# Slot stores moved into the next turn with two under way, row factors and the factor for v moved up, an expert number kept in its register

## The chip, the cores and the metric

One core of a Trainium2 chip runs the whole program. It has TensorE (PE, matrix products), VectorE (DVE), ScalarE (ACT), GpSimd (POOL) and SyncE (SP, which issues most of the DMAs), each with a queue of its own that it works off in order; they wait for each other through semaphores. The metric is the time of one execution on the device, in microseconds. Three runs of the kernel before have a median of 1376.44 us (1376.25 to 1381.25).

## The reference

The input is x, 8 batches of 1024 rows of 256 numbers. Each row is normalised (layer norm, no scale or bias), and two branches read the result xn; the output is x plus both branches, and the second branch contains xn once more.

```
xn  = layernorm(x)
Q, K, V = heads(xn @ W + b)                       # 16 heads of 16
Qp, Kp  = relu((Q or K) / its norm @ projection) + 0.1   # 64 features
att = (Qp @ (Kp^T V)) / (Qp . sum(Kp))            # per batch and head
y1  = att @ Wo + bo
p   = softmax(xn @ router^T); the 2 best of 8 experts, weights renormalised
slot of a pair = rank among the pairs of its expert; ranks of 2561 and more fall out
y2  = sum over the 2 experts of  silu(xn @ w1[e]) @ w2[e] * weight  + xn
out = x + y1 + y2
```

The rank runs over all 8192 rows in order, so the expert part can begin only when the last batch has its slots.

## The kernel before

The kernel has two stages. The attention stage goes through the eight batches in turns; turn b finishes the attention of batch b and prepares batch b+1 (its normalised rows, its q, k and v, its norms, its first key features). Turns 0 to 6 are called "body"; turn 7, "tail", prepares nothing but works out the table of tiles for the second stage. Matrix products are done as three passes over 16-bit halves (high x high, high x low, low x high), and much of the work of ScalarE, VectorE and GpSimd is to split values into such halves. The expert stage goes through 71 tiles of 256 or 128 rows: gather the rows, turn them by a DMA transpose, first layer (`hidden`), silu, split, second layer (`expert_out`), scale, and add into the output with an accumulating DMA.

Nothing plans the order of the work; it is written out by hand, one list of calls for each engine and turn (`pe_turn`, `act_turn`, `dve_turn`, `pool_turn`, `sp_turn`).

Where the change touches this:

- *Slots.* VectorE's `choose` (L1287 on) finds the two experts of each row, TensorE counts ranks, and `place` (L1312) works out the slot number of each of the 2 x 1024 pairs and a record (row number, weight); it ends at L1332 with `slots_ready`. GpSimd's `scatter` (L1064) then sends them to a table in device memory: 16 indirect DMAs of 128 records of 8 bytes (L1073). In the body it holds the sixth store until the fifth q/k product of the next batch is there, and the eleventh until the second output product (`out1`) is. All stores count on one semaphore, `meta_stored`; `place` waits for the stores of the turn before, since slots and records have one buffer.
- *GpSimd's queue in a turn:* `x_low` twice (low halves of the normalised rows, L1030), `scatter`, `norm_refine` (14 small operations at L1057 to L1062, Newton steps for the norms of the second half of the batch, from VectorE's guess at L1192), `v_total` (three additions, L1035, L1037, L1039).
- *VectorE's queue at a turn's end:* drain of the first two output products (L1396), `v_over_norm` of the first half, `row_sums`, `norms` of the second half (it ends with the guess), drain of the last two output products, `w_low` (L1247, low half of a piece of expert 0's weights, turns 0 to 3 only), `row_factors` (L1218: 15 small dependent operations, an inverse square root for the layer norm of batch b+2; turns 0 to 5), `v_over_norm` of the second half (L1282 to L1284; it needs the refined norms and gives TensorE the v rows for its last key-value sums, L801). The next turn begins with `choose` and `normalise_rows` (L1233), and then the copy of the key-value bank (L1406).
- *TensorE's queue at a turn's end:* second o transpose (L844), squares (L746), two v products (L737), `k_features` of group 0 (L773, 48 matmuls), the last two output products (L858), two v products, `k_features` of the groups 1 to 3 with the key-value sums (L801) between them. In turn 7 the attention products (L832) follow with transposes and output products; SyncE stores these and then begins the transposes of the expert stage (L453).
- *Expert number.* `hidden` and `expert_out` both read the expert of their tile from a table into a register (L949, L967).
- *End of the stores.* Before the expert stage GpSimd waits for all 128 stores (L1133), loads the first four pieces of the table (L1142) and gathers the first rows (L1150).

Of the kernel before, what the change touches and what calls it, by code (L numbers as in the profile page):

```python
# [11 lines left out]
P = 128  # L12
# [5 lines left out]
NT = S // P  # L18
# [137 lines left out]
def moe_attention(nc, x, Wq, bq, Wk, bk, Wv, bv, Wo, bo, proj_t, router_t, w1, w2, out):  # L156
# [6 lines left out]
    with ExitStack() as ctx:  # L163
# [112 lines left out]
        slot_i = view([2, NT], I32)  # L276
        rec = view([2, NT, 2], I32)
# [65 lines left out]
        meta_stored = sem("meta_stored")  # L343
# [603 lines left out]
        def hidden(pe, t, u, first):  # L947

            e = pe.value_load(tab[0:1, 0, bass.ds(t, 1)], min_val=0, max_val=E - 1)  # L949
            hold(pe, w_lo, e * 4 + 4)  # L950
            pe.wait_ge(rows_turned[t % XT], ring(t))
            n = blocks(t) * P
            for j in range(4):
                if not first:
                    pe.wait_ge(mh_silu, t * 4 + j - 3)
                for i2 in range(2):
                    c = 2 * j + i2
                    for i, (wl, xl) in enumerate(PASSES):
                        for k in range(KC):
                            mm = nc.tensor.matmul(  # L960
                                big[j][:, i2 * n:(i2 + 1) * n],
                                we[:, bass.ds(e * EXPERT + (k * 2048 + wl * 1024 + c * P), P)],
                                moe_xT[t % XT][:, xl * KC + k, 0:n], start=(i == 0 and k == 0), stop=(i == 2 and k == KC - 1))
                mm.then_inc(mh_filled, 1)

        def expert_out(pe, t, u, first):
            e = pe.value_load(tab[0:1, 0, bass.ds(t, 1)], min_val=0, max_val=E - 1)  # L967
# [14 lines left out]
        def _(pe):  # L982
# [30 lines left out]
            def group(g, first=False, last=False):  # L1013
                for u in range(LASTG if last else GRP):
                    t = g * GRP + u
                    hidden(pe, t, u, first and u == 0)
                    if not (first and u == 0):
                        expert_out(pe, t - 1, u - 1 + GRP, first and u <= 2)

            group(0, first=True)  # L1020
            for g in range(1, NG - 1):
                group(g)
            group(NG - 1, last=True)
            expert_out(pe, MT - 1, LASTG - 1, False)


# [37 lines left out]
        def scatter(pool, b, phase):  # L1064

            pool.wait_ge(slots_ready, b + 1)
            for n in range(TOPK * NT):
                k, t = n // NT, n % NT
                if phase == "body" and n == 5:
                    pool.wait_ge(qk_filled, (b + 1) * QK_USES + 5)  # L1070
                if phase == "body" and n == 10:
                    pool.wait_ge(attn_filled, nth("attn", "out1", b))
                nc.gpsimd.indirect_dma_start(meta, bass.IndirectOffsetOnAxis(slot_i[:, k, t:t + 1], 0),  # L1073
                                             rec[:, k, t, :], None).then_inc(meta_stored, 16)

        def pool_turn(pool, b, phase):
            if phase == "tail":
                scatter(pool, b, phase)
# [3 lines left out]
            scatter(pool, b, phase)  # L1082
            norm_refine(pool, b + 1, 1)
            v_total(pool, b + 1)

        @block.gpsimd
        def _(pool):
# [45 lines left out]
            pool.wait_ge(meta_stored, 16 * TOPK * NT * B)  # L1133
# [178 lines left out]
        def place(dve, b, first):  # L1312
# [13 lines left out]
            if not first:  # L1326
                dve.wait_ge(meta_stored, b * 16 * TOPK * NT)
            cha.step(v.tensor_copy(rec[:, :, :, 0], tok_f[:, :].unsqueeze(1).broadcast_to([P, TOPK, NT])))
            cha.step(v.tensor_copy(rec[:, :, :, 1].bitcast(F32), gate))
            cha.link(v.tensor_copy(slot_i, slot))  # L1330
# [68 lines left out]
        def dve_turn(dve, b, phase, first=False):  # L1399
# [39 lines left out]
            if body:  # L1439
# [3 lines left out]
                norms(dve, phase, b + 1, 1)  # L1443
            out_drain(dve, phase, b, 1, first)
            if b < 4:
                w_low(dve, 0, b)
            if body:
                if b + 2 < B:
                    row_factors(dve, b + 2)
                v_over_norm(dve, b + 1, 1, chp)  # L1450
# [179 lines left out]
```

## Time and profile before

| what | value |
|---|---|
| median of three runs | 1376.44 us |
| the profiled execution | 1379.23 us |
| its span | 1377.6 us |
| TensorE busy | 1184.8 us (86%) |
| VectorE busy | 833.8 us (61%) |
| ScalarE busy | 619.8 us (45%) |
| GpSimd busy | 673.8 us (49%) |
| granted TensorE clock, mean | 0.930 |
| first matmul of the expert stage | 643.52 us from the span's start |

The busy times are sums over an execution in which the attention stage takes the first 643 us and the expert stage the rest. In the expert stage TensorE is busy without pause and everything else follows it; in the attention stage all engines are between 4 and 9 tenths busy, and the time is made by who waits for whom. The page names lines of the kernel as L1073, and a tile that lies in the large common buffer is called "area", whatever it holds.

### The profile page before, as it was taken

What the parts mean: (1) busy time and instruction counts of PE and PEld (TensorE: products, weight loads), DVE (VectorE), ACT (ScalarE), POOL (GpSimd) and SP (SyncE); (2) the same over time, 40 slices, a digit from 0 to 9 for tenths busy, and PEclk for the clock granted to TensorE, in tenths of its full rate; (3) what the DMA queues carried; (4) which work ended last, traced back from release to release, by engine and by line L of the source; (5) the groups of instructions that cost most, each with busy time, mean ns of one, the idle gap of its engine ahead of it and who ended that gap; (6) DMA issues with size and microseconds to landing.
All of it is one profiled execution on the core that took longest, in us unless ns stands there. A gap on an engine that the chain in (4) does not pass through costs nothing.

```text
span 1377.6 us, 37711 instructions
## 1 busy us (share of the span) xinstructions
PE 1184.8 (86%) x14168; PEld 948.1 (69%) x14168; DVE 833.8 (61%) x1953; ACT 619.8 (45%) x1101; POOL 673.8 (49%) x646
## 2 busy tenths in 40 slices
PE   4778786868787868736999999999999999999996
PEld 2545454555555555514888888888888888888875
DVE  6787978797888878553655554554444444444432
ACT  3566664766575766513434443442332333233221
POOL 3326171625344353453455555555555555555542
PEclk9789897989798898857999999999999999999999
DMA  4102011020202010105455655554544444444430
GB/s 150 46 32 78 33 53 58 25 86 17 94 17 79 14 51 2 33 2 123 102 122 125 134 128 116 131 104 76 75 75 81 73 77 78 76 78 74 69 56 11
DMA packets 145224, 98.28 MB, mean 71 GB/s; under 512 B 88257, under 2 KB 138690, under 8 KB 145058
## 3 DMA queue, kind: packets, MB, share of 16 engines
q1 hardware_dynamic: 112770, 61.10, 16.9%
q0 software_dynamic: 32288, 34.78, 15.6%
q8 instruction: 127, 2.08, 0.6%
q14 instruction: 39, 0.32, 0.1%
HBM read 44.13 MB, written 34.92 MB: 57 GB/s over the span
## 4 chain that ended last, share of the span: by engine, by line
PE 73%; DVE 11%; ACT 8%; issue 7%; DMA 1%; POOL 0%; SPq 0%; another core or an unknown queue 0%; DVEq 0%; ACTq 0%; POOLq 0%
PE bank L960 26%; PE bank L976 26%; DVE area L1353 4%; PE bank L712 4%; PE bank L832 3%; PE bank L858 3%; PE bank L773 2%; PE bank L737 2%; PE bank L818 2%; PE bank L801 2%; ACT area L509 2%; ACT area L511 1%; PE bank L746 1%; PE bank L844 1%; ACT area L571 1%
## 5 line engine op out<-in xcount | busy, mean ns | idle before, releaser
L960 PE MATMUL bank<-area 128*128 128x256 f16 (+1 forms) x3408 | 375.3, 268 | 7.2 <-DMA area<-xg 6.2
L976 PE MATMUL bank<-area 128*128 x3240 | 365.5, 273 | 5.0 <-DVE area L1526 5.0
L960 PEld LDWEIGHTS bank<-area 128*128 x3408 | 324.0, 98 | 49.0 <-issue 9.1
L1524 DVE TENSOR_SCALAR area<-area 128x512 f16<-128x512 f32 (+1 forms) x284 | 125.6, 442 | 370.7 <-ACT area L636 320.5
L976 PEld LDWEIGHTS bank<-area 128*128 128x128 f16 x3240 | 316.1, 98 | 43.2 <-issue 6.2
L1157 POOL DMA_INDIRECT out_dram<-area,mt x135 | 218.4, 1618 | 220.4 <-ACT area L646 191.0
L1073 POOL DMA_INDIRECT slot_table<-area x128 | 138.3, 1081 | 223.4 <-DVE dump_f L1332 173.6
L636 ACT ACTIVATE area<-bank 128x512 f32<-128x512 f32 (+1 forms) x284 | 163.5, 576 | 181.7 <-PE bank L960 159.3
L1526 DVE SCALAR_TENSOR_TENSOR area<-area 128x512 f16<-128x512 f32 (+1 forms) x284 | 189.3, 666 | 9.8
L646 ACT ACTIVATE area<-bank,mt 128x256 f32<-128x256 f32 x135 | 57.1, 471 | 294.0 <-PE bank L976 290.9
L1150 POOL DMA_INDIRECT xg<-xn_split,mt x135 | 136.9, 1014 | 42.6 <-issue 40.8
L529 ACT ACTIVATE area<-bank 128x512 f16<-128x512 f32 x128 | 67.0, 603 | 72.7 <-PE bank L832 50.3
L1142 POOL DMA_DIRECT2D mt<-slot_table x71 | 52.7, 743 | 88.0 <-issue 84.2
L712 PE MATMUL bank<-area,w_hl 128*128 128x512 f16 x384 | 90.8, 395 | 1.3 <-ACT area L547 1.3
L1353 DVE SCALAR_TENSOR_TENSOR area<-bank,area 128x512 f16<-128x512 f32 x128 | 79.7, 683 | 12.7 <-ACT area L529 11.3
L832 PEld LDWEIGHTS bank<-area 128*128 128x128 f16 x1536 | 45.9, 106 | 57.1 <-issue 43.5
L832 PE MATMUL bank<-area 128*128 128x34 f16 x1536 | 49.1, 190 | 41.1 <-issue 27.6
L1030 POOL TENSOR_TENSOR area<-area 128x1024 f16<-128x1024 f32 x16 | 34.9, 2182 | 83.9 <-ACT area L541 83.9
L773 PE MATMUL bank<-p_hl,area 32*128 32x128 f16 x1536 | 53.1, 223 | 21.2 <-issue 21.2
L712 PEld LDWEIGHTS bank<-area,w_hl 128*128 128x128 f16 x384 | 38.0, 101 | 47.1 <-issue 8.7
L773 PEld LDWEIGHTS bank<-p_hl,area 32*128 32x128 f16 x1536 | 42.5, 97 | 30.8 <-issue 28.3
L818 PE MATMUL bank<-area,p_hl 32*128 32x512 f16 x384 | 47.0, 467 | 18.6 <-DVE area L1353 17.1
(192 smaller groups left out, 1361.1 us busy)
## 6 DMA issues: line engine op xcount, KB each, us to landing
w_raw<-in_w_dram SPq DMA_DIRECT2D x18, 512.0 KB
area<-in_x_dram SPq DMA_DIRECT2D x16, 512.0 KB, 5.4
xn_split<-area SPq DMA_DIRECT2D x16, 512.0 KB, 2.9
out_dram<-area SPq DMA_DIRECT2D x32, 256.0 KB
area<-in_w_dram SPq DMA_DIRECT2D x14, 512.0 KB
xg<-xn_split,mt POOLq DMA_INDIRECT x135
area<-xg SPq DMA_TRANSPOSE x135
out_dram<-area,mt POOLq DMA_INDIRECT x135
```

The costliest lines, as they stand in the source:

```text
L636: nc.scalar.activation(h32[j].rearrange("p a b -> p (a b)")[:, 0:n], big[j][:, 0:n], ACT.Silu, scale=1.0 / R_SCALE).then_inc(mh_silu, 1)
L712: mm = nc.tensor.matmul(big[n][:, :], w_hl[:, wl, k, c0:c0 + P], xT[half][:, xl * KC + k, :], start=(i == 0 and k == 0), stop=(i == 2 and ...
L773: mm = nc.tensor.matmul(big[j][:, c:c + P], k_hl[g // 2][rows_, m, kl, tok:tok + P], p_hl[rows_, pl, m, j * P:(j + 1) * P], start=(i == 0) ...
L832: mm = nc.tensor.matmul(dst[:, p_ * KVW:(p_ + 1) * KVW], rq[:, p_, rl, tl * P:(tl + 1) * P], kv_hl[:, kl, p_, :], start=(i == 0), stop=(i ...
L960: mm = nc.tensor.matmul(big[j][:, i2 * n:(i2 + 1) * n], we[:, bass.ds(e * EXPERT + (k * 2048 + wl * 1024 + c * P), P)], moe_xT[t % XT][:, ...
L976: mm = nc.tensor.matmul(yb[:, a * D:(a + 1) * D], hT[u % 2][:, c, hl, a * P:(a + 1) * P], we[:, bass.ds(e * EXPERT + off, D)], start=(c == ...
L1073: nc.gpsimd.indirect_dma_start(meta, bass.IndirectOffsetOnAxis(slot_i[:, k, t:t + 1], 0), rec[:, k, t, :], None).then_inc(meta_stored, 16)
L1150: nc.gpsimd.indirect_dma_start(xg[:, t % XR, a, :], None, xs, bass.IndirectOffsetOnAxis(mt[:, u % GRP, a, 0:1], 0)).then_inc(rows_in[t % X ...
L1157: nc.gpsimd.indirect_dma_start(orows, bass.IndirectOffsetOnAxis(mt[:, u % GRP, a, 0:1], 0), y_sb[u % 2][:, a, :], None, bounds_check=last_ ...
L1353: v.scalar_tensor_tensor(rq[:, p_, 1, :], big[n % BIG_BANKS][:, :], 0.0, rq[:, p_, 0, :], ALU.max, ALU.subtract).then_inc(qf_split, 1)
L1524: v.tensor_scalar(hi, h, H_SCALE, None, ALU.mult).then_inc(mh_step, 1)
L1526: v.scalar_tensor_tensor(lo, h, H_SCALE, hi, ALU.mult, ALU.subtract).then_inc(mh_split, 1)
```

## The change

- The slot numbers and records get two buffers each, and the one semaphore of the stores becomes four: two for even and two for odd batches, used in turn by a batch's even and odd stores. A store from the third on waits until the store two places ahead of it has landed, so at most two are under way. This holds in the last turn too.
- In the body the stores of batch b-1 are issued in turn b, from the point where the seventh attention product (`ab6`) of batch b is there; the two holds inside the sequence are gone. Turn 0 stores nothing. Turn 6 stores batch 5, then the first three of batch 6, then does the refinement and `v_total`, then the other 13 of batch 6. Turn 7 stores batch 7 as its slots are ready.
- VectorE does `row_factors` right after the guess, ahead of the drain of the last two output products, and `v_over_norm` of the second half ahead of `w_low`.
- `hidden` returns the register with the expert number, and `expert_out` uses it.

```diff
-        def expert_out(pe, t, u, first):
-            e = pe.value_load(tab[0:1, 0, bass.ds(t, 1)], min_val=0, max_val=E - 1)
+            return e
+
+        def expert_out(pe, t, u, first, e):
...
-        def scatter(pool, b, phase):
-
-            pool.wait_ge(slots_ready, b + 1)
-            for n in range(TOPK * NT):
+        def scatter(pool, b, n0, n1):
+
+            if n0 == 0:
+                pool.wait_ge(slots_ready, b + 1)
+            for n in range(n0, n1):
                 k, t = n // NT, n % NT
-                if phase == "body" and n == 5:
-                    pool.wait_ge(qk_filled, (b + 1) * QK_USES + 5)
-                if phase == "body" and n == 10:
-                    pool.wait_ge(attn_filled, nth("attn", "out1", b))
-                nc.gpsimd.indirect_dma_start(meta, bass.IndirectOffsetOnAxis(slot_i[:, k, t:t + 1], 0),
-                                             rec[:, k, t, :], None).then_inc(meta_stored, 16)
+                if n > 1:
+                    pool.wait_ge(meta_stored[b % 2][n % 2], 16 * (b // 2 * NT + n // 2))
+                nc.gpsimd.indirect_dma_start(meta, bass.IndirectOffsetOnAxis(slot_i[b % 2][:, k, t:t + 1], 0),
+                                             rec[b % 2][:, k, t, :], None).then_inc(meta_stored[b % 2][n % 2], 16)
 
         def pool_turn(pool, b, phase):
             if phase == "tail":
-                scatter(pool, b, phase)
+                scatter(pool, b, 0, TOPK * NT)
                 return
             for half in range(2):
                 x_low(pool, b + 1, half)
-            scatter(pool, b, phase)
+            if b > 0:
+                pool.wait_ge(attn_filled, nth("attn", f"ab{NT - 2}", b))
+                scatter(pool, b - 1, 0, TOPK * NT)
+            if b == B - 2:
+                scatter(pool, b, 0, 3)
             norm_refine(pool, b + 1, 1)
             v_total(pool, b + 1)
+            if b == B - 2:
+                scatter(pool, b, 3, TOPK * NT)
...
-            pool.wait_ge(meta_stored, 16 * TOPK * NT * B)
+            for n in range(4):
+                pool.wait_ge(meta_stored[n // 2][n % 2], 16 * TOPK * NT * B // 4)
...
-            if not first:
-                dve.wait_ge(meta_stored, b * 16 * TOPK * NT)
+            if b > 1:
+                for n in range(2):
+                    dve.wait_ge(meta_stored[b % 2][n], b // 2 * 16 * NT)
...
                 norms(dve, phase, b + 1, 1)
+                if b + 2 < B:
+                    row_factors(dve, b + 2)
             out_drain(dve, phase, b, 1, first)
+            if body:
+                v_over_norm(dve, b + 1, 1, chp)
             if b < 4:
                 w_low(dve, 0, b)
-            if body:
-                if b + 2 < B:
-                    row_factors(dve, b + 2)
-                v_over_norm(dve, b + 1, 1, chp)
```

## Rows read from the trace of the kernel before

**Rows 1.** Costly groups of the page: operation, count | busy, mean | idle before, releaser.
```profile
L976 PE MATMUL bank<-area 128*128 x3240 | 365.5, 273 | 5.0 <-DVE area L1526 5.0
```

**Rows 2.** Chain of waits, end of turn 2: start, length, what.
```profile
276.95 2.29 DVE area L1191
```

**Rows 3.** Timeline of VectorE, turn 3: start, length, operation [idle before].
```profile
339.64 0.23 DVE L1192 TENSOR_SCALAR area<-area 128x128 int32<-128x128 int32 x1
344.86 0.69 DVE L1396 SCALAR_TENSOR_TENSOR area<-bank,area 128x512 f32<-128x512 f32 x1 [4.99 <-PE bank L858]
...
347.78 1.22 DVE L1247 SCALAR_TENSOR_TENSOR area<-w_raw,area 128x1024 f16<-128x1024 f32 x1
...
356.79 0.63 DVE L1292 MAX8 area<-area 128x8 f32<-128x8 f32 x8
...
362.02 0.42 DVE L1406 COPY area<-bank 128x256 f32<-128x256 f32 x1
```

**Rows 4.** Timeline of GpSimd, turn 3.
```profile
317.42 1.07 POOL L1073 DMA_INDIRECT slot_table<-area  x1 [22.15 <-DVE dump_f L1332]
...
340.52 0.47 POOL L1057 TENSOR_TENSOR area<-area 128x128 f32<-128x128 f32 x1
...
347.05 0.54 POOL L1062 TENSOR_SCALAR area<-area 128x128 f32<-128x128 f32 x1
```

**Rows 5.** Timeline of TensorE, turn 3.
```profile
308.83 2.88 PE L832 MATMUL bank<-area 128*128 128x34 f16 x96 [2.04 <-issue]
...
330.94 1.06 PE L844 MATMUL bank<-ident,area 128*128 128x128 f16 x16
...
337.42 0.86 PE L773 MATMUL bank<-p_hl,area 32*128 32x128 f16 x31
...
341.82 0.43 PE L773 MATMUL bank<-p_hl,area 32*128 32x128 f16 x9 [1.17 <-issue]
...
345.29 1.84 PE L858 MATMUL bank<-wo_hl,area 128*128 128x256 f16 x12
...
348.42 1.31 PE L773 MATMUL bank<-p_hl,area 32*128 32x128 f16 x48
...
357.73 1.93 PE L801 MATMUL bank<-area 128*32 128x64 f32 x64 [3.04 <-DVE area L1284]
```

**Rows 6.** Timelines of TensorE, GpSimd and SyncE, last turn.
```profile
603.99 1.38 PE L832 MATMUL bank<-area 128*128 128x34 f16 x43 [2.03 <-issue]
...
615.64 1.17 PE L832 MATMUL bank<-area 128*128 128x34 f16 x35 [0.53 <-issue]
...
617.27 0.79 POOL L1142 DMA_DIRECT2D mt<-slot_table  x1 [3.80 <-DVE area L1369]
...
623.18 1.39 POOL L1150 DMA_INDIRECT xg<-xn_split,mt  x1 [1.73 <-DMA mt<-slot_table]
624.88 2.02 POOL L1150 DMA_INDIRECT xg<-xn_split,mt  x1 [0.30 <-issue]
...
638.44 6.17 SPq L453 DMA_TRANSPOSE area<-xg  x4
```

**Rows 7.** Timeline of VectorE, before turn 0.
```profile
48.28 0.17 DVE L1221 TENSOR_SCALAR area<-area 128x8 f32<-128x8 f32 x1
...
51.51 0.15 DVE L1226 SCALAR_TENSOR_TENSOR area<-area 128x8 f32<-128x8 f32 x1
```

**Rows 8.** Timeline of GpSimd, the last accumulating store.
```profile
1370.94 1.55 POOL L1157 DMA_INDIRECT out_dram<-area,mt  x1 [1.44 <-DMA out_dram<-area,mt]
```

**Rows 9.** Timelines of VectorE and GpSimd, end of turn 6.
```profile
567.64 1.92 DVE L1283 COPY area<-area 128x64 f32<-128x64 f32 x1
...
571.25 0.58 DVE L1294 TENSOR_TENSOR area<-area 128x8 f32<-128x8 f32 x1
...
576.77 0.42 DVE L1406 COPY area<-bank 128x256 f32<-128x256 f32 x1 [3.05 <-PE bank L801]
...
571.88 0.72 POOL L1039 TENSOR_TENSOR area<-area 128x256 f32<-128x256 f32 x1
```

More of the change, by code:

```diff
@@ L275, in moe_attention @@
         gate = view([2, NT], F32)
-        slot_i = view([2, NT], I32)
-        rec = view([2, NT, 2], I32)
+        slot_i = [view([2, NT], I32) for _ in range(2)]
+        rec = [view([2, NT, 2], I32) for _ in range(2)]
         tb = v32.rearrange("p a b -> p (a b)")
@@ L342, in moe_attention @@
         table_cleared = sem("table_cleared")
-        meta_stored = sem("meta_stored")
+        meta_stored = [[sem(f"meta_stored{i}{j}") for j in range(2)] for i in range(2)]
         o_ready, o_high = sem("o_ready"), sem("o_high")
@@ L1011, in _, with group @@
             wait_read(pe, "attn", "tab", B - 1)
-            def group(g, first=False, last=False):
+            def group(g, e, first=False, last=False):
                 for u in range(LASTG if last else GRP):
                     t = g * GRP + u
-                    hidden(pe, t, u, first and u == 0)
+                    e_next = hidden(pe, t, u, first and u == 0)
                     if not (first and u == 0):
-                        expert_out(pe, t - 1, u - 1 + GRP, first and u <= 2)
-            group(0, first=True)
+                        expert_out(pe, t - 1, u - 1 + GRP, first and u <= 2, e)
+                    e = e_next
+                return e
+            expert = group(0, None, first=True)
             for g in range(1, NG - 1):
-                group(g)
-            group(NG - 1, last=True)
-            expert_out(pe, MT - 1, LASTG - 1, False)
+                expert = group(g, expert)
+            expert = group(NG - 1, expert, last=True)
+            expert_out(pe, MT - 1, LASTG - 1, False, expert)
         def x_low(pool, b, half):
@@ L1325, in place @@
             cha.link(v.tensor_tensor(gate[:, 1, :], gate[:, 0, :], eg, ALU.mult))
-            if not first:
-                dve.wait_ge(meta_stored, b * 16 * TOPK * NT)
-            cha.step(v.tensor_copy(rec[:, :, :, 0], tok_f[:, :].unsqueeze(1).broadcast_to([P, TOPK, NT])))
-            cha.step(v.tensor_copy(rec[:, :, :, 1].bitcast(F32), gate))
-            cha.link(v.tensor_copy(slot_i, slot))
+            if b > 1:
+                for n in range(2):
+                    dve.wait_ge(meta_stored[b % 2][n], b // 2 * 16 * NT)
+            cha.step(v.tensor_copy(rec[b % 2][:, :, :, 0], tok_f[:, :].unsqueeze(1).broadcast_to([P, TOPK, NT])))
+            cha.step(v.tensor_copy(rec[b % 2][:, :, :, 1].bitcast(F32), gate))
+            cha.link(v.tensor_copy(slot_i[b % 2], slot))
             cha.step(v.tensor_scalar(tok_f[:, :], tok_f[:, :], float(S), None, ALU.add))
```

## The prediction

> **What bounds the kernel now.** I read the head of the page first (the table above): the span is 1377.6 us, the execution 1379.2, so 1.6 us lie around the span; the median of the three runs, 1376.4, is 2.8 below the profiled one. The list of costly groups shows that the expert stage has no slack for a cheaper issue: all 3240 second-layer matmuls together have 5.0 us of idle time ahead of them [rows 1]. What can move is the attention part, up to the first expert matmul at 643.5 us, and within it I went by turns. Turn b finishes attention of batch b and prepares batch b+1; I take turn 3 as the pattern of turns 0 to 5. The chain of waits runs over VectorE at the turn's end, with a shift of eight words that took 2.29 us at the end of turn 2 [rows 2]. VectorE's own timeline shows why: the square-root guess is out at 339.9, VectorE then idles 4.99 us for TensorE's third output product, drains it at 344.9 and only later does the row factors; the choice of experts starts at 356.8 and the copy of the key-value bank, from which the next turn runs, is at 362.0 [rows 3]. GpSimd's timeline has the 16 stores from 317.4 to 340.5, and the norm refinement (14 small operations) right behind, 340.5 to 347.6 [rows 4]. TensorE's timeline has the third thing: 48 feature matmuls that take 1.31 us at 348.4 take 4.83 at 337.4, in dribs of a few with gaps of some 1.2 us, for as long as the stores last; the two output products behind them end at 347.1 [rows 5]. The last turn shows the same on a larger scale: 96 attention matmuls that take 2.88 us elsewhere [rows 5] last from 604.0 to 616.8, again until the stores end; SyncE issues the first transposes at 638.4, behind the last output store [rows 6].
>
> **The change, part by part.**
>
> *Row factors moved up.* Before, they stand between the last drain and the factor for v; after, in the 4.99 us in which VectorE waits. Beside the norm refinement the same 15 operations took 3.4 us in the prologue, 48.3 to 51.7 [rows 7], so they end at 339.9 + 3.4 = 343.3. Cover: TensorE's output products, which are done (below) at 343.8. If that cover were gone, the drains would come up to 3.4 us late.
>
> *Stores.* After, turn 3 stores batch 2's slots, from the seventh attention product on: 308.83 + 3/4 of 2.88 = 311.0 [rows 5]. They no longer wait for this batch's slots (317.4 in [rows 4]). The new wait: store n starts when n-2 is complete. Behind it on GpSimd's queue stand the other stores, the refinement and v's total, and TensorE waits for both results. The trace has no wait for a single store. From below: an accumulating store shows 1.44 us from the end of its issue to the release of the next [rows 8], so 0.96 + 1.44 = 2.4 from start to release for a store of 0.96; a table load shows 1.73 [rows 6], which gives 2.7. From above: 3.80 us from the end of the last slot store to the first table load, which holds other things too [rows 6]: 4.8. Half of it is the pace: 1.2 to 2.4 us, never under the issue pace of 1.27. I take 1.4, nearest to the accumulating store. Then 16 stores last 22.4 us and end at 333.4, 6.5 us ahead of the guess: the refinement starts at 340.0 and ends 7.1 later, at 347.1 [rows 4].
>
> The Trainium skill, "DMA: Bandwidth & Descriptors" (section on the anatomy of one DMA, SWDGE path), gives a fixed 2.0 us for such a DMA, most of it the receipt of the write. By it, an estimate, the limit of two never acts and the pace stays 1.27; the sum would gain 0.5 us in the last turn. The rows above lie longer, and I go by them.
>
> *The dribs.* With the stores over at 333.4, the 48 matmuls at 337.4 take 1.31: done at 338.7, and the two output products, in the 5.1 us from 342.0 to 347.1 that they took before [rows 5], at 343.8. What remains open is whether TensorE then dribbles earlier, in 325 to 333 (a rival).
>
> *Behind it.* Drains 343.8 to 344.5. The factor for v waits for the refinement, 347.1. It now runs beside v's total, as in turn 6, where its copy took 1.92 us instead of some 0.2 [rows 9]: about 1.9 + 1.7 = 3.6, to 350.7. The low half of the weights (1.2) follows. In turn 6 the operation that met v's second addition was held until 571.8, 1.2 us past its place [rows 9]; the same for the weights gives 353.1. Then choice, rows and copy as before, 362.0 - 356.8 = 5.2 [rows 3]: 358.3, with seams 358.6. Gain 3.4 us a turn. The Trainium skill, "SBUF — State Buffer" (who interferes with whom), speaks against this part: a VectorE instruction with two SBUF inputs is shut out for the whole of a GpSimd instruction that reads SBUF. [...]
>
> TensorE's own path to the copy allows it: its last sums waited 3.04 us for that factor before [rows 5], and it comes 3.3 earlier (343.8 for 347.1), 6.3 in all. Bounds of the turn: 0 (TensorE or ScalarE takes over at once) to 4.9 (no collision of the weights). Turns 0 to 5: 6 x 3.4 = **20.4**. Turn 0 has no stores at all, turns 4 and 5 no weights; I leave both at the same.
>
> *Turn 6* has no row factors. 19 stores x 1.4 = 26.6 fit into the 28.9 between product and guess. The dribs there end with the drains; the bank's copy waits 3.05 us for TensorE [rows 9], so TensorE's gain of about 3.4 passes, less what the refinement takes: **3.3**.
>
> *Last turn.* TensorE's 96 matmuls without dribs save 12.8 - 2.9 = 9.9 us; with 3.3 the transposes could start 13.2 earlier, at 625.2. The gathers bind next. v's total follows the last rows of v, 3.3 us earlier; I count 2.6 of it, as it meets the factor for v again: it ends at 570.0 instead of 572.6 [rows 9]; then 13 + 16 stores at 1.4 end at 610.6, against 613.5: the table loads and gathers come 2.9 earlier, the second gather of the first tile ends at 624.0 and lands some 1.7 later, 625.7 [rows 6]. So 12.7 in all, **9.4** beyond turn 6. Bounds: at a pace of 1.27, 9.9; at 2.4, a loss of 20.
>
> *Nothing*: the kept expert number removes 71 register loads from TensorE's queue; they are issued ahead, under matmuls that follow each other, and the 5.0 us of idle time end with VectorE's split [rows 1]. Bounds: 0 to 5.0. The wait before the slots are written now asks for stores of two turns ago: done, 0. The four last waits are one wait for the last store.
>
> Sum: 20.4 + 3.3 + 9.4 = 33.1; 1379.2 - 33.1 = 1346.1, and 2.8 less on the median's scale: **1343 us**.
>
> **Rivals.**
> - *The dribs move.* If TensorE dribbles from the tenth store or so whatever the limit, it now does so from 325 to 333.4, in the first two output products and the transposes: some 40 matmuls at the pace of 17 in 4.0 us of [rows 5]. They would end near 336 instead of 332.0 [rows 5]; I take 1.5 of it as covered by VectorE, the guess comes 2.5 later, and a turn gains 0.9: 5.4, and in the last turn only the 2.9 by which the stores end earlier. 8.3 in all: 1368. For it: only stores explain the dribs in the rows, and at 1.4 the limit changes the pace little. Against: the transposes at 330.9 ran in one piece beside the tenth store [rows 5].
> - *The limit is dear (slower).* A store seen after 4.1 us gives a pace of 2.05. Turn 3's stores then end at 343.8, and the turn gains nothing; turn 6's 19 push the refinement back 11.6 us and the copy 4.7; 29 stores then end at 640, 27 us late, of which the 10.1 us that the first rows stood ready before 638.4 absorb a part: 17 us later, 1393. It decides from a pace of some 1.75 on. For it: the 4.8 in [rows 6]. Against: 2.4 and 2.7.
> - *All terms at their better end*, 4.9 a turn, 9.9 at the end: 42.6, 1334.
> - *No change:* the time freed goes into ScalarE's or TensorE's waits in each turn, 0 to 5 in all: 1374.
>
> **Numbers.** 1343: 0.52, with its own range 1334 to 1357. Moved dribs 1368: 0.18. Dear limit 1393: 0.13. Better end 1334: 0.10. No change 1374: 0.07. The range 1327 to 1373 leaves out the dear limit and little else. 0.5% is 6.9 us, about what a measurement can tell: faster 0.76 (two thirds of the moved dribs among them), same 0.11, slower 0.13.
>
> **What would show it.** Right: 48 feature matmuls in 1.3 us in each turn; stores 1.3 to 1.5 us apart from the seventh product on; turns of 69 us instead of 72.2; 96 matmuls in about 3 us in the last turn; an expert stage as long as before. Wrong: stores 2 us apart; small matmuls in dribs at 325 to 333; VectorE waiting for the refinement past 348; a first gather later than 623.2 - 20.4 - 2.9 = 600.

## The result, and the profile after

The changed kernel takes 1362.4 us (median of 10 runs, 1353.5 to 1373.4), beside 1379.0 for the kernel before in the same runs: a ratio of 0.9863, 95% interval 0.9826 to 0.9900. In a second session it was 0.9865 (0.9836 to 0.9894). So it is faster by some 17 us, half of the 33 forecast; 1362 lies inside the range and 19 us above the point, nearer to the rival in which the held-up work moves (1368). The profiled executions differ by 19.3 us (1359.9 for 1379.2; spans 1358.1 and 1377.6), and this is where (ahead of the first copy the changed kernel loses 0.2):

| stretch | before, us | after, us | gain | forecast |
|---|---|---|---|---|
| first to eighth copy of the key-value bank (seven turns) | 506.9 | 494.9 | 12.0 | 23.7 |
| eighth copy to first expert matmul | 66.8 | 63.2 | 3.6 | 9.4 |
| expert stage | 734.1 | 729.9 | 4.1 | 0 |

Each of the three terms is off. The list of costly groups has the third; it answers [rows 1]:

```profile
L977 PE MATMUL bank<-area 128*128 x3240 | 365.4, 273 | 0.0
```

The idle time ahead of the second-layer matmuls is gone, 5.0 before, 0.0 now.

Turn 3 went as forecast. VectorE (start, length, operation, idle before it), beside [rows 3]:

```profile
335.01 0.26 DVE L1270 COPY area<-bank 128x128 f32<-128x128 f32 x1
...
339.06 0.26 DVE L1235 SCALAR_TENSOR_TENSOR area<-area 128x8 f32<-128x8 f32 x1
339.24 1.27 DVE L1406 SCALAR_TENSOR_TENSOR area<-bank,area 128x512 f32<-128x512 f32 x2
343.09 0.55 DVE L1291 RECIPROCAL area<-area 128x64 f32<-128x64 f32 x1 [2.58 <-POOL area L1065]
...
346.43 2.29 DVE L1256 SCALAR_TENSOR_TENSOR area<-w_raw,area 128x1024 f16<-128x1024 f32 x1
348.64 0.63 DVE L1301 MAX8 area<-area 128x8 f32<-128x8 f32 x8
353.88 0.41 DVE L1416 COPY area<-bank 128x256 f32<-128x256 f32 x1
```

Row factors straight behind the guess, both drains, a wait for the refinement, the division, then the weights' low half, held to 2.29 us. From the copy of the norms at 335.01, with which the guess begins, to the bank's copy are 18.9 us, before 22.9 ("from guess to copy" from here on); the turn lasts 69.15 us (284.73 to 353.88), forecast 69. GpSimd, beside [rows 4]:

```profile
306.52 1.05 POOL L1075 DMA_INDIRECT slot_table<-area  x1 [16.39 <-PE bank L832]
...
310.42 0.96 POOL L1075 DMA_INDIRECT slot_table<-area  x1 [1.57 <-DMA slot_table<-area]
...
330.80 1.83 POOL L1075 DMA_INDIRECT slot_table<-area  x1 [0.54 <-DMA slot_table<-area]
335.88 0.45 POOL L1060 TENSOR_TENSOR area<-area 128x128 f32<-128x128 f32 x1 [3.25 <-DVE area L1201]
```

The third store waits for the first and starts 3.9 us behind it; the sixteenth starts at 330.80, a pace of 1.62 us. The refinement stands 3.25 us idle for the guess: the stores are out of its way. TensorE's 48 feature matmuls, beside [rows 5], run without gaps:

```profile
333.85 1.14 PE L773 MATMUL bank<-p_hl,area 32*128 32x128 f16 x42
334.83 0.33 PE L773 MATMUL bank<-p_hl,area 32*128 32x128 f16 x6
```

The other turns lasted 69.40, 74.28, 71.01, 71.57, 69.91 and 69.59 us (turns 0, 1, 2, 4, 5, 6). From guess to copy all seven turns gain, 26.3 us in sum (16.8 to 18.9 us each, before 19.9 to 23.0); from the copy to the next guess they lose 14.3. Turn 1 loses most, 6.1, here TensorE, ScalarE and VectorE:

```profile
174.17 1.06 PE L844 MATMUL bank<-ident,area 128*128 128x128 f16 x16
...
178.38 1.04 ACT L571 CAST area<-area 128x1024 f16<-128x1024 f32 x1 [2.72 <-remote]
...
184.40 0.75 DVE L1264 SCALAR_TENSOR_TENSOR area<-bank,bqk_w,area 128x512 f16<-128x512 f32 x1 [3.65 <-issue]
...
189.27 1.93 PE L746 MATMUL bank<-area,hsel 128*32 128x512 f32 x8 [4.37 <-DVE area L1406]
```

ScalarE waits for the transposes of L844, which are done at 175.2, and starts at 178.38, with a releaser that the view can't name ("remote"); VectorE and TensorE are late behind it. The last turn, beside [rows 6]:

```profile
593.13 2.02 PE L832 MATMUL bank<-area 128*128 128x34 f16 x58 [2.03 <-issue]
595.57 0.32 PE L832 MATMUL bank<-area 128*128 128x34 f16 x5 [0.43 <-issue]
596.34 1.11 PE L832 MATMUL bank<-area 128*128 128x34 f16 x33 [0.45 <-issue]
...
608.48 0.96 POOL L1075 DMA_INDIRECT slot_table<-area  x1 [0.30 <-issue]
613.09 0.79 POOL L1151 DMA_DIRECT2D mt<-slot_table  x1 [3.65 <-issue]
...
619.08 1.03 POOL L1159 DMA_INDIRECT xg<-xn_split,mt  x1 [1.84 <-DMA mt<-slot_table]
```

The 96 attention matmuls take 4.3 us (12.8 before), with two short gaps; 29 stores from 561.70 on, 1.67 apart, then the table and at 619.08 the first gather, where 600 was forecast.

**What "remote" is.** An engine that has done its part raises a semaphore by an increment; the trace keeps a record of most of them. I set each increment against the end of the instruction that makes it, in order, semaphore by semaphore (ends of matmuls are modelled). Turn 1 of the changed kernel, and turn 3 of the one before:

```
after:  instruction ends   increment recorded   late
L844        174.78              176.81          2.03
L844        175.23              178.30          3.07   (ScalarE's L571 starts at 178.38)
L712        176.53              179.07          2.55
L712        177.82              179.15          1.33
L712        179.12              179.23          0.11
before:
L858        329.39              332.76          3.37
L858        331.12              332.90          1.78
L844        331.57              332.99          1.42
L844        332.01              333.08          1.07
L773        338.28              342.02          3.74   (ScalarE's L521 starts at 342.02)
```

TensorE's increments are held and then come in a row. In the kernel before, ScalarE's rectifier got its signal 3.7 us late:

```profile
342.02 2.07 ACT L521 ACTIVATE area<-bank 128x512 f32<-128x512 f32 x4 [3.44 <-remote]
```

TensorE's own work is held up in the same stretch. These are the dribs of [rows 5], behind the 31 matmuls at 337.42:

```profile
338.93 0.26 PE L773 MATMUL bank<-p_hl,area 32*128 32x128 f16 x2 [0.65 <-issue]
340.40 0.25 PE L773 MATMUL bank<-p_hl,area 32*128 32x128 f16 x2 [1.21 <-issue]
```

In this group of 48 the code lets TensorE wait ahead of the first and of the 25th matmul only, so no wait stands where these gaps are, and TensorE is back at its pace at 341.82, before ScalarE starts. Late signals and dribs come together; which makes the other, or whether both have one cause, is not shown.

Increments of VectorE, ScalarE and GpSimd were in no trace over 0.8 us late (60 to 640 us), as far as they are recorded: up to the first expert matmul the kernel before has records of some 96% of TensorE's increments and 87 to 88% of VectorE's and ScalarE's, e5, e6 and e7, which leave the indirect stores out, of over 99%. TensorE's, counted where over 1 us late, up to the eighth copy:

| kernel | late increments | sum, us | longest | eighth copy | first expert matmul |
|---|---|---|---|---|---|
| before | 38 | 98.8 | 4.2 | 576.8 | 643.5 |
| after | 26 | 63.0 | 4.6 | 565.0 | 628.2 |
| after, second profile (e11) | 16 | 30.1 | 4.1 | 557.8 | 618.8 |
| e1 VectorE edit alone | 33 | 73.0 | 3.7 | 564.1 | 630.4 |
| e2 stores without VectorE edit | 15 | 29.0 | 4.5 | 557.0 | 623.3 |
| e3 no limit | 32 | 110.3 | 11.7 | 576.7 | 642.7 |
| e4 second load | 8 | 13.7 | 2.2 | 556.4 | 623.4 |
| e5 no stores, new order | 0 | 0 | | 550.1 | 614.5 |
| e6 no stores, old order | 0 | 0 | | 541.8 | 606.4 |
| e7 plain stores | 0 | 0 | | 541.3 | 597.8 |
| e8 one under way | 10 | 21.6 | 3.5 | 572.9 | 634.8 |
| e9 one under way, early | 9 | 10.3 | 1.5 | 555.3 | 624.1 |
| e10 ordered rows | 39 | 96.8 | 4.1 | 574.3 | 641.8 |
| e12 two, then one | 30 | 64.1 | 4.7 | 570.9 | 635.0 |

### The profile page after: what moved, and what is told of

It reads as the page before. It is cut to its first block, busy times and chain, and to the rows that moved or that the text cites. A ratio compares the mean times of both kernels' runs of the same rounds, so it can differ in the third digit from the quotient of the medians.

```text
span 1358.1 us, 37504 instructions
## 1 busy us (share of the span) xinstructions
PE 1180.7 (87%) x14168; PEld 943.0 (69%) x14168; DVE 831.4 (61%) x1953; ACT 619.0 (46%) x1101; POOL 680.8 (50%) x646
## 4 chain that ended last, share of the span: by engine, by line
PE 66%; DVE 9%; ACT 9%; POOL 5%; issue 5%; DMA 4%; another core or an unknown queue 1%; POOLq 0%; SPq 0%; DVEq 0%; ACTq 0%
PE bank L960 27%; PE bank L977 26%; PE bank L712 3%; PE bank L832 3%; DMA slot_table<-area 2%; ACT area L509 2%; PE bank L737 2%; DVE area L1363 2%; PE bank L818 2%; ACT area L511 2%; ACT area L529 1%; DVE area L1222 1%; ACT area L562 1%; ACT area L576 1%
## 5 line engine op out<-in xcount | busy, mean ns | idle before, releaser
L712 PE MATMUL bank<-area,w_hl 128*128 128x512 f16 x384 | 93.1, 403 | 1.3 <-ACT area L547 1.3
L832 PEld LDWEIGHTS bank<-area 128*128 128x128 f16 x1536 | 45.7, 106 | 50.4 <-issue 31.1
L712 PEld LDWEIGHTS bank<-area,w_hl 128*128 128x128 f16 x384 | 38.6, 103 | 48.8 <-issue 11.7
L737 PE MATMUL bank<-w_hl,area 128*128 128x264 f16 x384 | 54.2, 289 | 11.0 <-ACT area L576 6.5
L737 PEld LDWEIGHTS bank<-w_hl,area 128*128 128x128 f16 x384 | 36.2, 101 | 38.6 <-issue 12.4
```

Source lines behind the costliest of these rows:

```text
L712: mm = nc.tensor.matmul(big[n][:, :], w_hl[:, wl, k, c0:c0 + P], xT[half][:, xl * KC + k, :], start=(i == 0 and k == 0), stop=(i == 2 and ...
L737: mm = nc.tensor.matmul(dst[:, 0:D + E], xT[half][:, xl * KC + k, tl * P:(tl + 1) * P], w_hl[:, wl, k, 2 * D:], start=(i == 0 and k == 0), ...
L832: mm = nc.tensor.matmul(dst[:, p_ * KVW:(p_ + 1) * KVW], rq[:, p_, rl, tl * P:(tl + 1) * P], kv_hl[:, kl, p_, :], start=(i == 0), stop=(i ...
```

## The experiments

**e1, the VectorE edit alone.** The kernel before with

```
                norms(dve, phase, b + 1, 1)
+               if b + 2 < B:
+                   row_factors(dve, b + 2)
            out_drain(dve, phase, b, 1, first)
+           if body:
+               v_over_norm(dve, b + 1, 1, chp)
            if b < 4:
                w_low(dve, 0, b)
-           if body:
-               if b + 2 < B:
-                   row_factors(dve, b + 2)
-               v_over_norm(dve, b + 1, 1, chp)
```

> The kernel before with the VectorE edit alone: row factors right after the guess, division of the values ahead of the weights' low halves; stores, buffers and expert number as before. Theory (the stretch from the guess to the bank's copy wins by this edit, and the changed kernel gives half of it back because its stores now run beside ScalarE's feature work between the copy and the guess): the stretch from guess to copy falls from 22.2 to about 18 us in turns 0 to 5 (6 x 4 = 24 us), the stretch from copy to guess stays at 50 to 53 us, and the kernel takes 20 to 24 us less than before, so less than the changed kernel. Rival (ScalarE's stalls come with the shorter turn, not with the stores): the stretch from copy to guess grows by the same 6.4, 0.9, 1.1, 0.7, 1.6 us, and the gain is 12 us or less. Rival of the prediction's own open question (with the stores where they were, refinement ends at 347.6, later than in the changed kernel, and the division waits for it): gain 3 us a turn, 18 us.

Ratio 0.9959 (0.9943 to 0.9974), 5 us. Not the 20 to 24 of the theory nor the 18 of the second rival; it lies within the first rival's 12, but the stretch from copy to guess does not grow by that rival's pattern (1.5, 2.7, 0.2 and 3.9 us in turns 0 to 3). In its profile the stretch from guess to copy falls to 18.9 to 20.5 us in turns 0 to 3 (22.8 to 23.0 before), less far than the 18 hoped for, and not in turn 4; the late increments stay (33).

**e2, the stores without the VectorE edit.** The changed kernel with the lines above put back.

> The changed kernel with VectorE's order of before: the moved stores with their limit, the two buffers and the kept expert number, without the row factors moved up. Theory: the row factors go back on the path, but TensorE's 48 matmuls run in one piece so out_drain comes up to 3.5 us earlier and takes their place: guess to copy 19 to 22 us; copy to guess as long as in the changed kernel (53 to 56 us): no gain in turns 0 to 6 (-3 to +10 us), and what is left is the last turn (about -3.5) and the expert stage (about -4): -10 to +3 us against before. Rival (the moved stores are where the gain comes from, since they take the pieces out of the 48 matmuls): -12 us or more.

Ratio 0.9794 (0.9766 to 0.9823): 25.4 us, the rival's side, and more than the whole change. From guess to copy the profile has 17.1 to 19.5 us (once 22.2) with the row factors where they were. So the stores alone give the four microseconds of a turn, and beside them the VectorE edit gains nothing: by the ratios it takes back 0.7% (0.9794 against 0.9863 and 0.9865, the intervals just apart, in different sessions). Its price there is less sure: e4 below has the edit too, ran in e2's session and is 6.9 us above it, of which some 4 are the second load's, and both profiles have the first expert matmul at 623.3.

**e3, no limit.** The changed kernel without

```
-               if n > 1:
-                   pool.wait_ge(meta_stored[b % 2][n % 2], 16 * (b // 2 * NT + n // 2))
```

> The changed kernel without the waits that keep two stores under way (16 stores in a row, all else as in the changed kernel; the waits before the table remain). Theory (stalls come from stores in quick succession, whichever place they have): the stores run 1.25 instead of 1.5 us apart, the stalls of ScalarE grow or become more, and the kernel is 0 to 10 us slower than the changed one; in the last turn 29 stores end about 7 us earlier, if their stalls hit TensorE again the gain there is eaten. Rival (the limit costs and brings nothing): 4 to 8 us faster than the changed kernel, by the last turn, with stalls as they are.

Ratio 1.0003 (0.9986 to 1.002): as slow as before, 1.4% over the changed kernel. The theory was right in its sign and too low in its size (0 to 10 us). In the profiles, though, the limit changes nothing in turns 0 to 5: 424.2 us without it, 425.3 with it, 437.4 in the kernel before. What it saves it saves in turn 6 (82.7 us without, 69.6 with) and behind it. Thirteen stores 1.26 us apart start at 561.05 there; VectorE's eighth copy and ScalarE's next step stand until they are nearly through:

```profile
576.74 0.42 DVE L1414 COPY area<-bank 128x256 f32<-128x256 f32 x1 [14.74 <-remote]
579.63 2.06 ACT L529 ACTIVATE area<-bank 128x512 f16<-128x512 f32 x4 [18.22 <-remote]
```

The increment that the copy waits for is recorded 11.7 us late, three more ahead of ScalarE's row 9.3 to 10.8.

**e4, the second load of the expert number.** The changed kernel with the `value_load` in `expert_out` put back.

> The changed kernel with the expert number loaded a second time ahead of each tile's output matmuls, as before. The prediction priced this at 0 to 5.0 us and took 0. If the expert stage (first expert matmul to the end, 734.2 us before and 730.0 after) is shorter because of the kept number, this kernel is 4 us slower than the changed one, by single-block tiles near the end, where TensorE stands about 0.5 us ahead of L977 in each. Rival (the 4 us come from tables or from transfers that start otherwise): no difference, within 1 us.

Ratio 0.9849 (0.9825 to 0.9872), no slower than the changed kernel as a whole. The stage alone says more: the idle time is back,

```profile
L978 PE MATMUL bank<-area 128*128 x3240 | 365.6, 273 | 5.1 <-DVE area L1537 4.2
```

and it lasts 734.3 us. In all fourteen traces it is 734.1 to 735.7 with the second load (before, e1, e4, e7, e10) and 729.6 to 731.2 without (the other nine). So the kept number is worth about 4 us, and the whole time hides it, since the attention stage scatters by more: 628.2, 618.8 and 623.4 us in three traces in which it is the same code, with 26, 16 and 8 late increments.

**e5 and e6, no slot stores**, in the new and in the old order of VectorE (`scatter` does nothing, its waits are gone). These two, e7 and e10 leave the right slots out of the table, so each was executed once and is read up to the first expert matmul.

> The changed kernel without any slot store and without the waits on them; the table of slots stays as cleared, so the expert stage adds nothing, and only the attention stage (to the first expert matmul) is read. Theory as it now stands (TensorE's semaphore increments arrive late, by 1 to 10 us, while slot stores are under way, and that is what stretches a turn): no increment of TensorE is more than 1 us late, the turns fall to copy to guess 50 us and guess to copy about 17.0 to 18.9 us, periods of 67 to 69 us in all turns, and the last bank copy comes at about 545 us (564.95 in the changed kernel). Rival (the stalls have another cause, as code loading): ScalarE's waits of 2.5 to 5.4 us stay, and the copy comes at 560 us or later.

> The same without slot stores, with VectorE's order of before: only the attention stage is read. It prices the VectorE edit with nothing disturbed. Prediction's step: the row factors cost 3.4 us a turn where they stand before the copy, so this kernel's last copy is 20 us later than without stores in the new order. Theory now: the 3.4 us of idle time that hid the row factors came from the late signals; without them refinement (7.1 us from the guess) covers the row factors in either order, and the difference is 0 to 1 us a turn.

Neither has a late increment in the turns, and ScalarE shows no wait for "remote" or "issue" over 1.2 us: the stalls are the stores'. The turns take 69.2 to 70.7 us in the new order and 67.8 to 68.7 in the old one (turns 0 to 4). So with nothing held up the VectorE edit costs: 8.3 us at the eighth copy (550.1 and 541.8), 8.1 at the first expert matmul, a little more than the 0 to 1 us a turn expected. VectorE in turn 3, first the new order, then the old:

```profile
330.59 0.26 DVE L1261 COPY area<-bank 128x128 f32<-128x128 f32 x1
...
334.51 0.15 DVE L1226 SCALAR_TENSOR_TENSOR area<-area 128x8 f32<-128x8 f32 x1
334.58 1.28 DVE L1394 SCALAR_TENSOR_TENSOR area<-bank,area 128x512 f32<-128x512 f32 x2
338.73 0.55 DVE L1282 RECIPROCAL area<-area 128x64 f32<-128x64 f32 x1 [2.87 <-POOL area L1065]
342.07 2.28 DVE L1247 SCALAR_TENSOR_TENSOR area<-w_raw,area 128x1024 f16<-128x1024 f32 x1
349.52 0.42 DVE L1404 COPY area<-bank 128x256 f32<-128x256 f32 x1
```

```profile
323.34 0.26 DVE L1261 COPY area<-bank 128x128 f32<-128x128 f32 x1
...
326.18 0.69 DVE L1394 SCALAR_TENSOR_TENSOR area<-bank,area 128x512 f32<-128x512 f32 x1 [1.04 <-PE bank L858]
326.78 1.21 DVE L1247 SCALAR_TENSOR_TENSOR area<-w_raw,area 128x1024 f16<-128x1024 f32 x1
...
331.26 0.15 DVE L1226 SCALAR_TENSOR_TENSOR area<-area 128x8 f32<-128x8 f32 x1
332.58 0.55 DVE L1282 RECIPROCAL area<-area 128x64 f32<-128x64 f32 x1 [1.16 <-POOL area L1065]
...
341.52 0.42 DVE L1404 COPY area<-bank 128x256 f32<-128x256 f32 x1
```

In the old order VectorE idles 1.04 us for the product, not 4.99, and drains, weights and row factors all fit under the wait for the refinement. The new order leaves 2.87 us of that wait empty and puts the weights, held to 2.28, behind the division. That is 3.3 of the 8.3 us (sums from guess to copy over the seven turns, 126.5 and 123.2); 4.2 lie between copy and guess and 0.7 ahead of the first copy, which I did not trace further.

**e7, plain stores**, in the kernel before:

```
-               nc.gpsimd.indirect_dma_start(meta, bass.IndirectOffsetOnAxis(slot_i[:, k, t:t + 1], 0),
-                                            rec[:, k, t, :], None).then_inc(meta_stored, 16)
+               row = (b * TOPK * NT + n) * P
+               pool.dma_start(meta[row:row + P, :], rec[:, k, t, :]).then_inc(meta_stored, 16)
```

> The kernel before with each indirect slot store replaced by a plain store of the same 128 records of 8 bytes to consecutive rows, from the same queue at the same places (the records are then in order of tokens and not of slots, so the expert stage works on other rows). Theory A (descriptors that GpSimd writes hold up TensorE's signals): no late increment, the 48 matmuls in one piece, about 25 us less by the first expert matmul. Theory B (many tiny writes hold them up, whoever describes them): late increments of 1 to 4 us as in the kernel before, from about the tenth store of a turn.

No late increment, turns of 68 us (0 to 5), first expert matmul 45.7 us earlier than in the kernel before. That looks like theory A, but the DMA view, by queue and packets over the stores of turn 3 (first before, then e7), denies it as it was put:

```profile
q0 software_dynamic: 480, 0.02, 1.6%
```

```profile
q0 software_dynamic: 477, 0.02, 2.4%
...
slot_table<-area POOLq DMA_DIRECT2D x16, 1.0 KB, 3.0
```

Plain stores went through the same software queue, with as many packets, landing 3.0 us after issue, and five or six of them were under way at once (five issued in 2.73 us). So neither the queue, nor tiny packets, nor their number under way holds up TensorE by itself. What is left is what the indirect form brings along; the plain stores also run in three short bursts (five, five and six), where the indirect ones last for 23 us.

**e10, ordered rows**, in the kernel before:

```
-           cha.link(v.tensor_copy(slot_i, slot))
+           cha.link(v.tensor_copy(slot_i, dump_f[:, :, :]))
```

> The kernel before with the indirect stores going to a fixed place for each token (rows two apart in the table's unused part) instead of the slots; the table stays as cleared, so the expert stage adds nothing and only the attention stage is read. It parts the two things that the plain stores changed at once: who writes the descriptors, and whether rows lie beside each other. If GpSimd's descriptors hold up TensorE's signals: late increments as in the kernel before (about 44, up to 4 us in the turns), periods of 72 us. If scattered rows do: none, periods of 68 us as with the plain stores.

39 late increments, 96.8 us, turns of 71.7 to 74.4 (0 to 5): as before. So it is not the scattered order of the rows; these rows are two apart, and whether rows side by side would do it was not tried with the indirect form. In e5 two increments of the last turn were late by 5.6 and 6.6 us, while eight indirect gathers ran 1.25 us apart: indirect loads in a row do it too. In the expert stage, where indirect DMAs come a few per tile, no trace has an increment over 0.8 us late.

**e8 and e9, one store under way.** Both have VectorE's old order; in e8

```
-               if n > 1:
+               one = b < B - 3
+               if one and n > 0:
+                   pool.wait_ge(meta_stored[b % 2][(n - 1) % 2], 16 * (b // 2 * NT + (n - 1) // 2 + 1))
+               elif n > 1:
...
-               pool.wait_ge(attn_filled, nth("attn", f"ab{NT - 2}", b))
-               scatter(pool, b - 1, 0, TOPK * NT)
+               scatter(pool, b - 1, 0, EARLY if b < B - 2 else TOPK * NT)
...
            v_total(pool, b + 1)
+           if 0 < b < B - 2:
+               scatter(pool, b - 1, EARLY, TOPK * NT)
```

with `EARLY = 13`, and in e9 all sixteen ahead of the refinement, turn 6 included, again without the wait for the seventh attention tile, and batch 6's behind the values' total.

> The changed kernel with VectorE's order of before, and in turns 1 to 5 one store under way instead of two, begun right after the rows' low halves without the wait for attention's seventh tile, 13 ahead of the refinement and 3 behind the values' total; turn 6 and the last turn with two under way. Theory (the lateness grows with the number of stores under way): no late increment in turns 1 to 5, periods near 68 us, and 5 to 10 us less than the kernel with the stores moved alone (1349.5), so a ratio to before of about 0.974. Rival (lateness is by stores in a row, not by those under way): late signals as before, ratio 0.98. Mishap to watch: 13 stores at about 3 us each reach past the guess, and refinement starts late: 1 to 3 us a turn lost.

e8: ratio 0.9941 (0.9922 to 0.996). Its only increments over 1.3 us late are in turn 6 and after it, which have two stores under way, and yet turns 1 to 4 take 71.1 to 72.8 us. The mishap is another one than I named. GpSimd and TensorE at the start of turn 2:

```profile
211.01 0.96 POOL L1078 DMA_INDIRECT slot_table<-area  x1 [1.56 <-DMA slot_table<-area]
212.00 2.13 POOL L1033 TENSOR_TENSOR area<-area 128x1024 f16<-128x1024 f32 x1
```

```profile
214.18 1.89 PE L725 MATMUL bank<-ident,area 128*128 128x128 f16 x16 [2.66 <-POOL area L1033]
```

The three stores behind the values' total hold the next rows' low half in GpSimd's queue, and TensorE waits 2.66 us for it.

> The changed kernel with VectorE's order of before, one store under way in turns 1 to 6, all 16 of the earlier batch begun right behind the second x_low (some 4 us behind the bank's copy) without the wait for the seventh attention tile, none between the values' total and the next x_low, which is what cost e8 about 3 us a turn; batch 6's sixteen behind the values' total of turn 6 and the last batch's with two under way. Theory (signals of TensorE are late by the number of software-described stores under way): no increment more than 1 us late in turns 1 to 6, 16 stores in about 42 us, done ahead of the guess, periods of 68 to 69 us, last bank copy at 545 to 550 us, 32 stores from there at 1.5 us, first expert matmul near 612 us: 1340 to 1346 us, ratio to before 0.975 to 0.979. Rival (a store early in the turn hits the attention matmuls just as e8's did, whatever x_low does): periods of 71 us as in e8, ratio 0.985 or more.

e9: ratio 0.9834 (0.9805 to 0.9862), between theory and rival. One increment is over 1.3 us late (1.5, at the end of turn 6, with two under way again); turns 0 to 6 take 68.3, 70.4, 69.2, 71.4, 68.2, 69.9 and 67.4 us. The sixteen stores last longer than the 42 us I gave them. GpSimd, turn 3, the first two and the last:

```profile
283.98 1.05 POOL L1077 DMA_INDIRECT slot_table<-area  x1 [0.16 <-issue]
287.23 0.98 POOL L1077 DMA_INDIRECT slot_table<-area  x1 [2.21 <-DMA slot_table<-area]
...
332.50 0.96 POOL L1077 DMA_INDIRECT slot_table<-area  x1 [2.50 <-DMA slot_table<-area]
```

That is 3.2 us each; they reach the guess, the refinement starts late and the stretch to the copy is 20.7 in that turn instead of 17.9.

**e11, the changed kernel again.**

> The changed kernel once more, beside e9 and the same runs of before, to have its ratio in the session of the other kernels, and a second profile of it: late increments are a matter of which signal a store meets, so their places will differ from the first profile, their number (some 20 to 45) not. Ratio 0.980 to 0.990.

Ratio 0.9865; the late increments are in other places, and there are 16 of them, fewer than the 20 to 45 expected.

**e12, two under way, then one, early**: e2 without the wait for the seventh attention tile, and from the ninth store on one under way.

> The changed kernel with VectorE's order of before; in turns 1 to 6 the first eight stores with two under way and the other eight with one, begun right behind the second x_low; turn 6's three stores of its own batch and the last turn as in the changed kernel. In the profiles so far, with two under way, TensorE's first increment that is over 1 us late came 12 to 20 us behind the first store, and with one under way there was none over 1.2 us. Theory (the signals are late by what has piled up of stores under way): late increments in turns 1 to 5 as few as in e9, stores done some 37 us behind the copy, well ahead of the guess, so without e9's tight end; turns of 68 to 69 us, 1342 to 1350 us, ratio 0.975 to 0.982. Rival (two under way are late wherever they run, as soon as the attention matmuls signal often): late increments between the copy and the guess again, ratio 0.983 or more.

Ratio 0.9887 (0.9853 to 0.992): the rival. ScalarE and TensorE in turn 2:

```profile
226.76 2.06 ACT L529 ACTIVATE area<-bank 128x512 f16<-128x512 f32 x4 [9.24 <-remote]
```

```profile
217.36 2.03 PE L832 MATMUL bank<-area 128*128 128x34 f16 x55 [1.70 <-ACT area L547]
219.85 0.29 PE L832 MATMUL bank<-area 128*128 128x34 f16 x4 [0.46 <-issue]
```

Its stores start at 214.26. With two under way TensorE's signals are late 4 us into the burst, beside the attention matmuls; in e2 the same stores start at the seventh tile, and the first increment over 1 us late in turn 2 comes at 249, 20 us in. With one under way no signal was more than 1.2 us late (turns 1 to 5 of e8 and e9); with two they can be, and how often is a matter of the place and of chance: 21, 12 and 2 in turns 1 to 5 of three executions with the same attention stage (after, e11, e4). The number under way goes with the pace (3.2 us from store to store in e9, 1.6 with two, 1.26 without a limit), and the two were not parted. The clock is a rival for part of what e8 and e12 lose: the mean granted TensorE clock from the first to the eighth copy is 0.85 and 0.83 of the full one there, 0.88 in the kernel before, the changed kernel and e2; whether it fell by itself or by TensorE's waits is not shown.

Of the kernels with indirect slot stores, e2 is the fastest: 25 us less than before, by the ratios some 9 less than the changed kernel.

## Why the prediction was half right

- *What bounds the kernel.* The place was right (guess to copy), and so was laying the dribs to the stores. What I missed is that the 4.99 us of [rows 3], read as a gap to be filled, are those dribs seen from VectorE (1.04 us in e6), and that the stores hold up TensorE's signals too.
- *Row factors moved up, 20.4 us in turns 0 to 5.* This is the step that failed. Its size was right for the stretch, 22.9 to 18.9, but it was booked to the wrong edit: e2 has 17.1 to 19.5 there without it (once 22.2). I took the cover of 4.99 us and the end of the "dribs" together, though the one exists only by the other. The forecast's own numbers would have said so: with the output products done at 343.8, the old order (drain 0.7, weights 1.2, row factors 3.4, then 3.6) reaches the choice at 352.7, an estimate, no later than the 353.1 of the new one: 1.4 us of the row factors lie under the refinement, which ends at 347.1, and the weights no longer stand behind the factor for v. e5 and e6 price the edit at 8.3 us lost. Where it stands with the held-up signals, in e1, it wins 5. The other sizes of this part held or were off by little: the factor for v took 3.4 us for 3.6, the weights 2.29 for 2.4, the two output products 3.2 (335.11 to 338.33) for 5.1.
- *Stores.* Pace 1.62 to 1.67, taken 1.4, bounds 1.2 to 2.4. Turn 3's ended well ahead of the guess as forecast. The Trainium skill, "DMA: Bandwidth & Descriptors" (anatomy of one DMA, SWDGE path), has a fixed 2.0 us per such DMA, by which the limit would never act; the trace disagrees, with 3.9 us from the first store to the third, and 3.2 on average from one to the next under a limit of one (e9).
- *The dribs vanish.* In k_features they do (42 + 6 matmuls without a gap). The open question was the right one: signals were late earlier in the turn, in the transposes (L844), as the rival had it, and in the q/k products (L712), but the wait was ScalarE's, and it came in some turns only. Against the kernel before, the stretch from copy to guess grew by 0, 6.1, 0.7, 1.1, 0.7, 1.5 and 4.3 us in turns 0 to 6 (turn 0 has no stores), 14.3 in sum, and took that from the 26.3 gained behind the guess. This part goes by the execution: it is 7.5 in e11 and 5.8 in e4, where the attention stage is the same code, and 2.3 in e5 without stores.
- *Turn 6, 3.3.* Minus 0.1 (69.49 to 69.59): its copy-to-guess stretch grew by 4.3, in which ScalarE's L571 waited 2.7 for "remote".
- *Last turn, 9.4.* 3.6. That the stores and gathers bind was right. From the first of the 29 stores to the last one's end are 47.7 us where 29 x 1.4 = 40.6 were counted, which is the difference but for 1.3.
- *Expert number, 0 of 0 to 5.0.* 4.1, near the upper bound: the view puts the end of the idle time down to VectorE's split, but it comes and goes with the load (0.0 after, 5.1 in e4).
- *The dear limit* did not come at a pace of 1.6: by e3 the limit pays, in turn 6 and behind it.

## What to carry to other kernels

Before a step is moved into a wait, ask what makes the wait and whether the same change removes it: two edits that live on one gap are not added. Where an engine starts late with its inputs long done and the view names no releaser, look at the records of the increments themselves; here all of them pointed at one engine's signals. Keep indirect DMAs from GpSimd few under way and apart from the stretch in which TensorE's signals drive the other engines, and do not let their waits stand ahead of vector work in the same queue.

## What had not been expected of the hardware

TensorE's semaphore increments are recorded up to 4.7 us late with two indirect stores under way, up to 11.7 without a limit, at most 1.2 with one (e9), and not late with plain ones; those of the other engines, as far as recorded, are not. The Trainium skill, "SBUF — State Buffer" (who interferes with whom), says that DMA never contends with a compute engine. The trace disagrees for TensorE's signals, and for some matmuls: while the increments of turn 1 are held, the 24 of L712 take 5.34 us, as in turn 3, which has none late, but beside stores 48 feature matmuls took 4.83 us for 1.31 [rows 5], and 72 attention matmuls 5.0 in turn 2 of e12 for 2.2 in the changed kernel. Whether TensorE makes the increment late or it is delivered late can't be told, as the ends of matmuls are modelled; nor what in the indirect form does it, since GpSimd's work on the indices, its longer time per store (0.96 us and 0.30 to the next, 0.55 for a plain one) and rows that are not side by side were not parted.
